# A decoder layer on one core: residual, norm and first feed-forward product taken group by group

### What is the reference?

```python
ln1 = layer_norm(x, gamma1, beta1)
qp, kp = relu(ln1 @ wq) + STAB, relu(ln1 @ wk) + STAB
att = (qp @ kvs) / (qp @ ksum)            # kvs, ksum: sums over a sequence, per head
add1 = att @ wo + x                       # the residual
ln2 = layer_norm(add1, gamma1, beta1)
h = gelu(ln2 @ w1 + b1)                   # 128 -> 512
out2 = gelu(h @ w2 + b2)                  # 512 -> 128
x1 = layernorm(x + (out2 + add1))
# cross-attention of x1 with the context y
q, k, v = x1 @ q_w.T, y @ k_w.T, y @ v_w.T
q, k = layernorm of each head's 8 features, then rope on q; softmax(q k) v
```

### What was edited?

VectorE takes residuals 0 and 1, normalises group 0, takes residual 2, the head norm of keys 2 and residual 3, then values 2, and then normalises groups 1 to 3. TensorE issues the products with `wo` with keys 2 after the second, then variances 2, the transposes of group 0 and the last keys, and then `ffn1` of group 0; the transposes of groups 1 and 2 come after that, those of group 3 after `ffn1` of group 1. ScalarE copies two groups of the attention's transposes before the first middle part, spreads the inverse roots, and applies gamma and beta to groups 1 to 3 between gelus. Transposes of the second norm use banks 4, 2, 3 and 3, the variances of key groups 2 and 3 bank 5, and two runs of `keep_clock` (7 and 11 products) are gone.

```diff
--- before.py
+++ after.py
@@ -254,6 +254,14 @@
 
             return (0, 0, 4, 5)[g] if t else (7 if g < G - 1 else 1)
 
+        def stat_bank(t, g):
+
+            return 5 if t == 0 and g >= 2 else var_bank(t, g)
+
+        def lnT_bank(n, g):
+
+            return (4, 2, 3, 3)[g] if n else g % 2
+
         def x1_bank(g):
 
             return (0, 0, 4, 5)[g]
@@ -460,9 +468,15 @@
 
             def rows_to_features(n, g):
                 pe.wait_ge(s_norm, G * n + g + 1)
-                if g >= 2:
-                    pe.wait_ge(s_lnT[n], g - 1)
-                transposes(g % 2, N, g, s_nT)
+                if n == 0 and g >= 2:
+                    pe.wait_ge(s_lnT[0], g - 1)
+                if n == 1 and g == 0:
+                    pe.wait_ge(s_att, G)
+                if n == 1 and 1 <= g <= 2:
+                    pe.wait_ge(s_add, g + 2)
+                if n == 1 and g == 3:
+                    pe.wait_ge(s_lnT[1], 3)
+                transposes(lnT_bank(n, g), N, g, s_nT)
 
 
             def qkv(g):
@@ -518,9 +532,13 @@
 
             def variances(t, g):
                 pe.wait_ge(s_sq[t], g + 1)
-                if t == 0:
+                if t == 0 and g < 2:
                     pe.wait_ge(s_vaug, g + 1)
-                mm(ps[:, var_bank(t, g), :], K["mean8"], SQ[t][:, cs(g)], start=True, stop=True).then_inc(s_var[t], 1)
+                if t == 0 and g == 2:
+                    pe.wait_ge(s_att, G)
+                if t == 0 and g == 3:
+                    pe.wait_ge(s_lv[0], 3)
+                mm(ps[:, stat_bank(t, g), :], K["mean8"], SQ[t][:, cs(g)], start=True, stop=True).then_inc(s_var[t], 1)
 
 
             pe.wait_ge(s_v1, 1)
@@ -563,32 +581,35 @@
                 if g >= 2:
                     pe.wait_ge(s_attTs, g - 1)
                 transposes(g % 2, KP, g, s_attT)
-            for g in range(G):
+            def attention_out(g):
                 pe.wait_ge(s_attTs, g + 1)
                 if g >= 2:
                     pe.wait_ge(s_add, g - 1)
                 for j in range(GB):
                     last = mm(ps[:, 2 + g % 2, j * P:(j + 1) * P], blk(QP, g * GB + j), WO, start=True, stop=True)
                 last.then_inc(s_ao, 1)
-                if g == 0:
-                    keys(2)
-                if g == 2:
-                    keep_clock(7, 4)
-                    variances(0, 2)
-
+
+            attention_out(0)
+            attention_out(1)
+            keys(2)
+            attention_out(2)
+            attention_out(3)
+            variances(0, 2)
+            rows_to_features(1, 0)
             pe.wait_ge(s_attTs, G)
-            keep_clock(11, 4)
-            for g in range(G):
-                rows_to_features(1, g)
+            keys(G - 1)
 
             def ffn1(g):
                 pe.wait_ge(s_lnT[1], g + 1)
                 for c in range(NF):
                     if g >= 1:
                         pe.wait_ge(s_g1, NF * (g - 1) + c + 1)
+                    elif c == 1:
+                        pe.wait_ge(s_lv[0], G)
                     elif c == 2:
                         pe.wait_ge(s_n8[0], G - 1)
-                        pe.wait_ge(s_lv[0], G - 1)
+                    elif c == 3:
+                        pe.wait_ge(s_vaug, G - 1)
                     mm(ps[:, 4 + c, :], W1[:, c * P:(c + 1) * P], LNT[:, cs(g)], start=True, stop=True).then_inc(s_f1, 1)
                     if g == 0 and c == 0:
                         variances(0, G - 1)
@@ -619,6 +640,8 @@
                 pe.wait_ge(s_g1, NF * (g + 1))
                 if g == 0:
                     pe.wait_ge(s_add, G)
+                if g == 1:
+                    pe.wait_ge(s_lnT[1], G)
                 if g >= 2:
                     pe.wait_ge(s_y, g - 1)
                 for c in range(NF):
@@ -629,18 +652,21 @@
                 pe.wait_ge(s_g2, g + 1)
                 transposes(2 + g % 2, LNT, g, s_yT)
 
-            pe.wait_ge(s_lnT[1], G)
-            keys(G - 1)
-            pe.wait_ge(s_att, G)
             pe.wait_ge(ld_ffn, 32)
             pe.wait_ge(ld_rows, 16)
             for g in range(G + 1):
                 if g < G:
                     ffn1(g)
+                if g == 0:
+                    rows_to_features(1, 1)
+                    rows_to_features(1, 2)
+                if g == 1:
+                    rows_to_features(1, 3)
 
                 if g == 2:
                     pe.wait_ge(s_n8[0], G)
                     pe.wait_ge(s_lv[0], G)
+                    pe.wait_ge(s_vaug, G)
                     keep_clock(5, 1)
                     x1_T(0)
                 if g == 3:
@@ -935,7 +961,7 @@
 
             def affine_T(n, g):
                 act.wait_ge(s_nT, G * n + g + 1)
-                A(LNT[:, cs(g)], ps[:, g % 2, :], ACT.Identity, bias=BETA, scale=GAMMA).then_inc(s_lnT[n], 1)
+                A(LNT[:, cs(g)], ps[:, lnT_bank(n, g), :], ACT.Identity, bias=BETA, scale=GAMMA).then_inc(s_lnT[n], 1)
 
             def square(t, g, done_mm, bias):
                 act.wait_ge(done_mm, g + 1)
@@ -945,7 +971,7 @@
 
             def head_inv_std(t, g):
                 act.wait_ge(s_var[t], g + 1)
-                A(RS[t][:, cs(g)], ps[:, var_bank(t, g), :], ACT.Ln, bias=1e-6).then_inc(s_lv[t], 1)
+                A(RS[t][:, cs(g)], ps[:, stat_bank(t, g), :], ACT.Ln, bias=1e-6).then_inc(s_lv[t], 1)
                 act.wait_ge(s_lv[t], g + 1)
                 A(RS[t][:, cs(g)], RS[t][:, cs(g)], ACT.Exp, scale=-0.5).then_inc(s_rs[t], 1)
 
@@ -993,19 +1019,27 @@
             head_inv_std(0, 0)
             square(0, 1, s_kc, KBC)
             head_inv_std(0, 1)
-            parts(0, 0)
-            for g in range(G):
+            def copy_attT(g):
                 act.wait_ge(s_attT, g + 1)
                 nc.scalar.copy(QP[:, cs(g)], ps[:, g % 2, :]).then_inc(s_attTs, 1)
+
+            high_part(0, 0)
+            copy_attT(0)
+            copy_attT(1)
+            middle_part(0, 0)
+            copy_attT(2)
+            copy_attT(3)
             square(0, 2, s_kc, KBC)
-            parts(0, 1)
+            inv_std(1, 0, 1e-6)
+            high_part(0, 1)
+            middle_part(0, 1)
             head_inv_std(0, 2)
-            for g in range(G):
-                inv_std(1, g, 1e-6)
-            for g in range(G):
-                affine_T(1, g)
+            inv_std(1, 1, 1e-6)
+            affine_T(1, 0)
             square(0, 3, s_kc, KBC)
+            inv_std(1, 2, 1e-6)
             head_inv_std(0, 3)
+            inv_std(1, 3, 1e-6)
             def gelu_rows(g):
                 act.wait_ge(s_f2, g + 1)
                 A(LNT[:, cs(g)], ps[:, 2 + g % 2, :], ACT.Gelu, bias=B2C).then_inc(s_g2, 1)
@@ -1024,6 +1058,10 @@
                         if g >= 2 and c == 0:
                             act.wait_ge(s_f2, g - 1)
                         A(HT[g % 2][:, c, :], ps[:, 4 + c, :], ACT.Gelu, bias=B1C[:, c:c + 1]).then_inc(s_g1, 1)
+                        if g == 0 and c < 2:
+                            affine_T(1, c + 1)
+                        if g == 1 and c == 1:
+                            affine_T(1, 3)
                 if g == 2:
                     copy_x1T(0)
                     gelu_rows(1)
@@ -1246,16 +1284,25 @@
                               RD[:, b, :][:, :, None].to_broadcast([P, H, HD]), ALU.mult)
                 last.then_inc(s_att, 1)
             head_norm(0, 1, KBC)
-            for g in range(G):
-                if g == 2:
-                    values(2)
+            def residual(g):
                 dve.wait_ge(s_ao, g + 1)
                 tt(ADD[:, cs(g)], ps[:, 2 + g % 2, :], X[:, cs(g)], ALU.add).then_inc(s_add, 1)
                 dve.wait_ge(s_add, g + 1)
                 mean_var(lambda b: blk(ADD, b), 1, g, s_mv)
-            for g in range(G):
+
+            def normalise_residual(g):
                 normalise(lambda b: blk(N, b), lambda b: blk(ADD, b), 1, g, s_rstd, s_norm)
+
+            residual(0)
+            residual(1)
+            normalise_residual(0)
+            residual(2)
             head_norm(0, 2, KBC)
+            residual(3)
+            values(2)
+            normalise_residual(1)
+            normalise_residual(2)
+            normalise_residual(3)
             values(3)
             head_norm(0, 3, KBC)
             def first_sum(g):
```

### What does the profiler show before the change?

The page is one execution under the profiler, slowest core; times in us unless marked ns, Lnnn a source line. Parts: engine busy times, 40 slices in busy tenths (PEclk is TensorE's granted clock), DMA queues, the critical chain, the costliest instruction groups (busy, mean ns, idle before and its releaser), DMA issues.

```text
span 301.1 us, 7184 instructions
## 1 busy us (share of the span) xinstructions
PE 253.5 (84%) x2295; PEld 185.5 (62%) x2295; DVE 180.9 (60%) x640; ACT 157.0 (52%) x388; POOL 109.4 (36%) x163
## 2 busy tenths in 40 slices
PE   0698777978888988789999889979989999989980
PEld 0477655764344435445555455638989998889970
DVE  3832455792032547788677869652764666786660
ACT  2234125364878888438675767643644444554340
POOL 5000013541331534245340462544262443455641
PEclk9999999999999999999999999985999999999996
DMA  7910202460299948704965000125012222000000
GB/s 200 331 38 0 75 0 64 133 120 0 67 205 214 294 131 170 142 6 121 258 123 141 3 3 12 40 65 149 29 41 60 64 73 61 20 22 18 23 17 17
DMA packets 27219, 26.73 MB, mean 89 GB/s; under 512 B 2959, under 2 KB 23696, under 8 KB 27186
## 3 DMA queue, kind: packets, MB, share of 16 engines
q1 hardware_dynamic: 25572, 23.52, 32.5%
q0 software_dynamic: 1328, 2.75, 2.6%
q10 hardware_dynamic: 288, 0.07, 0.1%
HBM read 17.20 MB, written 9.29 MB: 88 GB/s over the span
## 4 chain that ended last, share of the span: by engine, by line
PE 55%; DVE 15%; ACT 8%; DMA 8%; issue 6%; another core or an unknown queue 2%; POOL 1%; SPq 1%; ACTq 1%; DVEq 1%; POOLq 0%
PE ps L905 6%; PE ps L916 5%; PE ps L748 4%; PE ps L726 4%; PE ps L625 3%; DMA out_dram<-ADD,tok_u 3%; PE ps L864 3%; PE ps L451 3%; PE ps L479 3%; DVE M L1302 3%; DVE N L1187 2%; DMA WA<-in_attn_w_dram 2%; PE ps L592 2%; PE ps L457 2%; DMA QPK<-NEGM 2%
## 5 line engine op out<-in xcount | busy, mean ns | idle before, releaser
L1302 DVE TENSOR_REDUCE M<-ps 128x4 f32<-128x512 f32 x64 | 42.7, 685 | 12.8 <-PE ps L691 12.7
L1093 ACT ACTIVATE CTX<-ps 128x512 f32<-128x512 f32 x64 | 37.7, 601 | 23.8 <-PE ps L726 13.8
L1156 ACT ACTIVATE KPK<-ps,EB 128x128 f32<-128x128 f32 x64 | 19.8, 359 | 26.6 <-PE ps L905 21.0
L916 PE MATMUL ps<-EW,KPK 128*128 128x128 f32 x256 | 32.0, 277 | 0.4 <-DVE KPK L1527 0.3
L905 PE MATMUL ps<-QPK,EW 128*128 x256 | 31.6, 277 | 0.6 <-ACT QPK L1135 0.4
L916 PEld LDWEIGHTS ps<-EW,KPK 128*128 128x128 f32 x256 | 30.1, 192 | 0.8 <-DVE KPK L1527 0.8
L905 PEld LDWEIGHTS ps<-QPK,EW 128*128 128x128 f32 x256 | 29.8, 192 | 1.3 <-issue 1.2
L1694 POOL DMA_INDIRECT out_dram<-ADD,tok_u x16 | 16.1, 1004 | 32.7 <-DVE ADD L1516 32.7
L726 PE MATMUL ps<-QPK,KPK 49*128 49x128 bf16 x256 | 25.4, 220 | 2.9 <-ACT CTX L1093 1.6
L691 PE MATMUL ps<-KPK,QPK 48*128 48x128 bf16 x256 | 22.9, 218 | 1.2 <-DVE M L1302 1.2
L1661 POOL DMA_INDIRECT sorted_scratch<-KVS,posu x16 | 15.6, 977 | 21.1 <-DVE posu L1375 9.7
(11 more groups left out here) (250 smaller groups left out, 534.5 us busy)
## 6 DMA issues: line engine op xcount, KB each, us to landing
k_packed_scratch<-PART SPq DMA_DIRECT2D x24, 128.0 KB, 2.4
KPK<-k_packed_scratch SPq DMA_DIRECT2D x8, 384.0 KB, 6.4
q_packed_scratch<-PART SPq DMA_DIRECT2D x24, 128.0 KB, 2.7
QPK<-q_packed_scratch SPq DMA_DIRECT2D x8, 384.0 KB, 6.0
EW<-in_eW_dram SPq DMA_DIRECT2D x1, 2048.0 KB, 12.0
KPK<-sorted_scratch SPq DMA_DIRECT2D x24, 66.0 KB
X<-in_x_dram SPq DMA_DIRECT2D x4, 256.0 KB, 4.1
C<-in_constants_dram SPq DMA_DIRECT2D x1, 720.0 KB, 6.5
```

Source lines behind the costliest of these rows:

```text
L916: last = mm(ps[:, 4, 0:P], HE[:, c, :], EW2[:, e, c % NF, :], start=(c == 0), stop=(c == 2 * NF - 1))
L1093: A(EXPS[:, u % 4, :], ps[:, 2 + u % 2, :], ACT.Exp).then_inc(s_exp, 1)
L1156: last = A(HE[:, c, :], ps[:, k, (c % 2) * P:(c % 2 + 1) * P], ACT.Relu, bias=EB1[:, h, c:c + 1])
L1302: nc.vector.tensor_reduce(M[:, b % RING, c:c + 4], bank_rows(u % 2), AX.X, ALU.max).then_inc(s_max, 1)
```

### How long did it take before?

| | before |
|---|---|
| median of 3 runs | 304.03 us (302.71 to 304.28) |
| the profiled execution | 302.92 us, span 301.1 us |
| TensorE / its weight loads | 253.5 us (84%) / 185.5 us (62%) |
| VectorE | 180.9 us (60%) |
| ScalarE | 157.0 us (52%) |
| GpSimd | 109.4 us (36%) |
| granted TensorE clock, mean | 0.975 |
| chain that ended last | PE 55%, DVE 15%, ACT 8%, DMA 8%, issue 6% |

### What did the forecast say?

A chain across engines, no single engine, sets the end: first gelu 10.8 us earlier, 2.0 given back, 8.8 left, about one microsecond off for short waits, so 304.0 - 8 = 296.0 us, range 293.8 to 299.0.

### What happened to the run time?

Run time went down by 3.7%.

The changed kernel is faster: 292.66 us median of 10 executions beside 303.49 us of 10 of the kernel before, a ratio of 0.9625 with a 95% interval of 0.9588 to 0.9662, or 11.4 us (10.3 to 12.5). Some executions are several us longer, and two of these that were profiled show the granted clock at half for 20 to 24 us inside the attention; the ratios leave such executions out.

A forecast was written before the change was run, and what follows sets the result against it.

The forecast's parts named there:

- The limit is a chain across engines, and its first gelu waits for the last keys and the table load: Where the change acts, a chain across engines sets the end; first gelu at 65.4 instead of 76.21, 10.8 us earlier.
- First residual some 1.4 us earlier: Two copies ahead of ScalarE's 1.27 us wait on GpSimd: attention product 0 ends near 52.1, some 1.4 us earlier.
- 2.0 us are given back behind the first gelu: From first gelu to gelu of the output rows: 10.0 us instead of 8.0, with affines, key parts and transposes between.
- The shift of the rows' gelu reaches the end: Gelu of the output rows moves from 84.18 to about 75.4, and this 8.8 us shift should reach the end.
- One microsecond off for short waits left out: Over the whole forecast: short waits left out of the sum take about one microsecond of the gain.
- The sum by durations: Rows' durations added up to the gelu of the output rows: first gelu at 65.4, rows' gelu 8.8 us earlier.
- Behind the stretch order and waits stay: Behind the gelu of the output rows order and waits stay, so no gain or loss was counted there.
- Without the clock-keeping products the clock could halve over the first products: Two first products and keys: clock halves, about 10 us of TensorE work doubled, time 306 us; slower had chance 0.05.

### Why was the prediction right in kind and too small?

The forecast was 296.0 us (293.8 to 299.0); 292.7 us were measured, faster than the range.

**Main cause.** The change takes 9.76 us off the path up to the gelu of the first output rows, and the traces with the granted clock at 1.00 there split it into three, in the order in which the moves were undone. Undoing the pipelining alone (all transposes and affines ahead of the first gelu again) costs 3.95 us. Putting the last keys' product, square, variances, logarithm and exponential back between the affines and the gelu's table load then costs 3.00 us more. What is left, 2.81 us, belongs to the rest of the reordering; 1.34 us of it is how much earlier the first residual starts once two copies stand ahead of ScalarE's wait on GpSimd, and that edit alone made the kernel before 1.1 us faster (ratio 0.9964, 0.9933 to 0.9995), although in its profiled execution the clock fell to 0.59 and the gain was gone by that gelu. The remaining 1.5 us were not taken apart; candidates are that VectorE normalises the first group between the residuals, and that neither the last keys nor their variances wait any longer for the last affine or for the values. The other 1.6 us of the 11.4 us measured come behind the first maximum of the attention and are explained only in part (last but one point below).

**Point by point.**

- *The limit is a chain across engines, and its first gelu waits for the last keys and the table load.* Right: the first gelu moved 11.40 us against an event ahead of the change, where 10.8 was forecast. All engines but TensorE are as busy as before to within 0.7 us.
- *First residual some 1.4 us earlier.* Right: 1.34 us.
- *2.0 us are given back behind the first gelu.* The term was too large by 0.36 us: from the first gelu to that of the output rows it took 9.61 us instead of 7.97, so 1.64 us are given back. Which of the short terms in it was too long was not traced.
- *The shift of the rows' gelu reaches the end.* Right to the first maximum of the attention: that event follows the rows' gelu by 37.24 us before and by 37.23 after.
- *One microsecond off for short waits left out.* This step failed. The sum by durations gave 8.8 us and 8.0 were forecast; 9.76 were measured in the stretch, so the allowance took 0.8 us from a sum that was already 1 us short. Up to the first gelu the sum came out 0.6 us late even without those waits: 65.4, where 64.81 was measured on the time base of the kernel before (65.24 less the 0.43 us by which an event ahead of the change came later in that execution). Its terms missed both ways: the first normalisation took 1.81 us where a quarter of 4.52 was counted, and the variances of key group 2, counted behind it, ran beside it (in the changed kernel's trace from 56.88 to 57.90 us, the normalisation from 56.20 to 58.01).
- *Behind the stretch order and waits stay.* This step failed too, and by more: it put at nothing what measured 1.8 us in the profiled executions (gain of 9.77 us at the first maximum of the attention, 11.53 at the end) and 1.6 us by the ratio. With 9.8 us and nothing behind the stretch the forecast would have been 294.2 us. In both profiled executions the clock halves behind the attention, and 5.2 us of clock are missing from a stretch of 12 us before, 3.4 us after; 0.94 us of the gain arise at its end, where one product took 2.08 us before and 1.16 us after. Another 1.17 us arise later at a clock of 1.00 in both and were not traced, and 0.35 us were lost before. Over the executions behind the ratios (1 - mean clock) x span averages 7.0 to 7.4 us in three series of the kernel before and 5.9 us in nine of the changed one, so less clock is missing beyond the one profile too. Why was not settled; no run isolates it. With the pipelining undone and the clock kept, the kernel was 5.2 us faster than before by its ratio (0.9829, 0.9797 to 0.9861) and 5.23 us earlier at that maximum, so that no gain behind it shows there.
- *Without the clock-keeping products the clock could halve over the first products* (the way to 306 us). The mechanism exists, but the pipelined order avoids it. With those products taken out of the kernel before, TensorE idled 3.39 us, the clock fell to 0.50 (64 to 72 us), the last keys' product took 2.07 us instead of 1.12, and the kernel was slower by a ratio of 1.0054 (1.0017 to 1.0092). With the pipelining undone and no such products it idled 3.22 us, fell to 0.50 as well, and 6.4 us of the gain were gone where 3.95 are due to the order, which leaves 2.5 us to the clock. In the changed kernel TensorE's longest wait between 60 and 67 us is 0.69 us, and the clock is at 1.00. The Trainium skill, in "TensorE: Matmul & The Clock Gate", section "What's actually happening", says that a clock gate lets half or all of the clock's pulses through, by how busy TensorE has lately been; both levels, 1.2 and 2.4 GHz, and the order idleness first, half clock after, agree with these rows.

The first gelu sits right behind a table load that both kernels pay once here. The Trainium skill, "ScalarE: Activation LUTs", section "What ACT_TABLE_LOAD costs", puts a load at about 1283 ns and a drain at about 1380 ns on top of it. The load agrees with the trace (1.28 us at 63.94), the drain does not show: ScalarE's operation before the load ends at 63.92, and the gelu starts at 65.24, 0.02 us after the load's end. The measurement decides, and the forecast rightly priced the load at 1.28 us.

### What carries over to other kernels?

When a stage waits behind a switch of ScalarE's table, look for the last user of the old table: moving that user's whole chain ahead was worth 3.0 us here (measured without the pipelining), and starting the next stage group by group another 4.0. A reorder that fills TensorE's gaps with real work can also replace clock-keeping products; one that opened a gap of 3.2 us lost 2.5 us to the clock on top of 3.95 to the order, so compare orders only at the same granted clock. In a forecast, take an allowance for waits only where a row shows one that the sum leaves out, and give the part behind the change a bound of its own rather than nothing: here it carried 1.6 of 11.4 us.

### What did the runs show of the hardware?

- Idle stretches of TensorE of 3 us, with busy ones on both sides, went ahead of a halved clock: after 3.22 us (the pipelining undone) it was at half for some 7 us, and after 2.19 us and then 3.39 us (the clock-keeping products taken out of the kernel before) for some 10 us, and products took nearly twice as long (2.07 us against 1.12).
- Short gaps were no guarantee. In its profiled execution the kernel before kept its clock at 1.00 through a gap of 1.67 us at 50 us and gaps of up to 0.88 us from 56 to 69 us; with two copies moved ahead, and no gap above 0.87 us from 56 to 69 us, the clock averaged 0.59 from 68 to 72 us.
- A clock-keeping product of 128 x 128 floats took 0.23 us (4.63 us for 20, 10.06 us for 44). It costs nothing in a gap, but one that overruns it by 3.4 us costs all of that: the kernel with the last keys late had a ratio of 1.0026 with 44 such products and of 0.9914 with 28.
